# 32-row score tiles on compact keys, second-layer projections in the first attention, and re-split loads in a two-layer transformer kernel

## What was changed

Scores contract over the 32 rows of their head alone, pair n on row group n % 4 and into PSUM bank n % 4. Keys are kept once (`k0` [P, G, S], `k1` [P, C, S]), with no spreading DMA. The second layer's key and value projections go from the end of attention 0 to its start and middle. `ctxT`, `wk1`, `wv1` and the pack `r` get memory of their own, so that expert and down weights can be loaded earlier. Loads are cut and issued in another order and partly from other queues. The transposes of a pair use bank 4 + n % 2. The order table is new.

```diff
-S_RING, W_RING, WT_RING = 3, 3, 6
+S_RING, SM_RING, W_RING, WT_RING = RG, RG, 3, 6
-    "x": dict(mx_plus=2 * P, mx_minus=2 * P, wv0=C * D, vrow_a=D, vrow_b=D),
-    "r": dict(dv_plus=3 * P, dv_minus=3 * P, mxv_plus=2 * P, mxv_minus=2 * P),
+    "m": dict(mx_plus=2 * P, mx_minus=2 * P),
+    "w": dict(wv0=C * D, vrow_a=D, vrow_b=D),
...
-    scores 13, probs_T 8, probs_T 9, weigh 1, band_T 0, probs_T 10, unload 1, probs_T 11
-    scores 14, sums 2, rel_v 0, weigh 2, inverse 2, out0 0, ffn_stats 0, probs_T 12
-    scores 15, keys1 0, ffn_in 0, probs_T 13, probs_T 14, unload 2, sums 3, router 0, probs_T 15, values1 0, experts 0, weigh 3, inverse 3
-    up 0, band_T 1, unload 3, up 1, rel_v 1, up 2, out0 1, up 3, gelu 0, ffn_stats 1
+    keys1 0
+    scores 0
...
+    scores 7, values1 0, probs_T 2, sums 0, probs_T 3
+    scores 8
+    scores 9, inverse 0
+    scores 10, unload 0
+    scores 11, weigh 0, sums 1, probs_T 4, probs_T 5
+    scores 12
+    scores 13, probs_T 6, probs_T 7
+    scores 14
+    scores 15, inverse 1, weigh 1, band_T 0, unload 1, sums 2, probs_T 8, probs_T 9, rel_v 0
+    probs_T 10, sums 3, probs_T 11, out0 0, inverse 2, weigh 2, unload 2, probs_T 12, ffn_stats 0
+    probs_T 13, probs_T 14, probs_T 15, ffn_in 0, band_T 1, router 0, weigh 3, unload 3, inverse 3
+    experts 0, rel_v 1, up 0, out0 1, up 1, ffn_stats 1, up 2, ffn_in 1, gelu 0
...
-    up 12, gelu 2, gelu 3, l1_q 0, up 13, up 14
-    scores 16, up 15
-    scores 17, down 2
-    scores 18, ffn_out 1, l1_stats 1, down 3, probs_T 16, probs_T 17, probs_T 18
+    up 12, l1_q 0, up 13, up 14, up 15, gelu 3
+    scores 16
+    scores 17
+    scores 18
+    scores 19, down 2, ffn_out 1, down 3, probs_T 16, probs_T 17
...
@@ SyncE queue, start
-            for n in ("k", "c"):
+            zero_scratch(0)
+            for n in ("c", "k", "m"):
                 load_pack(n)
             sp.dma_start(const_mem[:, P:], consts[:, P:]).then_inc(const_loaded, 16)
-            load_pack("x")
+            zero_scratch(1)
+            for n in ("w", "v"):
+                load_pack(n)
...
-            load_pack("v")
             load_pack("r")
-            sp.dma_start(late_mem[:, :], late).then_inc(late_loaded, 16)
@@ SyncE queue, the weights' way through DRAM
+                    def band_back(half):
+                        sp.wait_ge(w_written[t], 16 * RG * (half + 1))
+                        sp.dma_start(band[:, t, half, :, :].rearrange("p j h -> p (j h)"), ...
+                    if half == 1:
+                        band_back(0)
                     sp.wait_ge(exped, RG * (u + 1))
                     for g, queries, keys in windows(t, MARGIN - key0[t]):
                         sp.dma_start(window(w_scr[t], g, half, 1), probs0[t][queries, half:half + 1, keys, :]...
-                    sp.wait_ge(w_written[t], 16 * RG * (half + 1))
-                    sp.dma_start(band[:, t, half, :, :].rearrange("p j h -> p (j h)"), ...
-                    if u == 2 * T - 1:
-                        sp.wait_ge(k1_ready, 1)
-                        sp.wait_ge(k1_zeroed, 1)
-                        for r in range(RG):
-                            own = slice(ROWS * r, ROWS * (r + 1))
-                            sp.dma_start(k1[own, r, :, :], k1_plain[own, :, :]).then_inc(k1_spread, 16)
+                    if half == 1:
+                        band_back(1)
@@ GpSimd
+            pool.wait_ge(rel_loaded[0], 16 * RG)
+            for e in range(2, E):
+                load_expert(e)
+            pool.wait_ge(v0_ready, 1)
+            pool.wait_ge(k0_ready[1], 2)
+            for e in range(2):
+                load_expert(e)
+            pool.dma_start(late_mem[:, 0:LATE_FIRST], late[:, 0:LATE_FIRST]).then_inc(late_loaded[0], 16)
+            pool.dma_start(rows[:, 0, :], rows_in[0:D].partition_broadcast(P)).then_inc(rows_loaded[0], 16)
...
-            load_expert(0)
-            pool.wait_ge(w_written[0], 16 * RG * C)
-            pool.dma_start(rows[:, :, :].rearrange("p r d -> p (r d)"), ...
-            for e in range(1, E):
-                load_expert(e)
+            pool.wait_ge(band_loaded[0], 16 * C)
+            pool.dma_start(wf, wf_in.rearrange("(i p) d -> p i d", p=P)).then_inc(wf_loaded, 16)
+            pool.dma_start(rows[:, 1:, :].rearrange("p r d -> p (r d)"), ...
+            pool.dma_start(late_mem[:, LATE_FIRST:], late[:, LATE_FIRST:]).then_inc(late_loaded[1], 16)
@@ ScalarE: the band goes out from here (before: SyncE); keys 2 and 3
+                act.dma_start(skewed(e_scr[t]), band[:, t, :, :, :].rearrange("p o j h -> p o (j h)")).then_inc(band_written[t], 16)
...
-            for r in range(RG):
-                own = slice(ROWS * r, ROWS * (r + 1))
-                for g in range(2, G):
-                    A.activation(k0[own, r, g, :], chunks(bank(K0_BANK[1]))[own, g - 2, :], ACT.Identity, bias=setup("bk")[own, g:g + 1])...
+            for g in range(2, G):
+                A.activation(k0[:, g, :], chunks(bank(K0_BANK[1]))[:, g - 2, :], ACT.Identity, bias=setup("bk")[:, g:g + 1])...
@@ VectorE: keys 0 and 1
-                    for r in range(RG):
-                        own = slice(ROWS * r, ROWS * (r + 1))
-                        V.tensor_tensor(k0[own, r, 0:2, :], chunks(bank(K0_BANK[0]))[own, :, :], step_bk[own, :, :], ALU.add)...
+                    V.tensor_tensor(k0[:, 0:2, :], chunks(bank(K0_BANK[0])), step_bk, ALU.add).then_inc(k0_ready[0], 1)
@@ TensorE: scores
+                    own = slice(n % RG * ROWS, (n % RG + 1) * ROWS)
                     for i, h in enumerate(heads_of(n)):
                         if a < T:
-                            q, k = q0[:, h // RG, of_tile(u)], k0[:, h % RG, h // RG, :]
+                            q, k = q0[own, h // RG, of_tile(u)], k0[own, h // RG, :]
                         else:
-                            q, k = q1[:, u, h % 2, h // H8, :], k1[:, h % H8 // 2, h // H8, 0:nk]
+                            q, k = q1[own, u, h % 2, h // H8, :], k1[own, h // H8, 0:nk]
                         ins = TE.matmul(bank(n % S_RING)[:, i * S:i * S + nk], q, k, start=True, stop=True)
```

More of the change, by code:

```diff
@@ L62 @@
     "c": dict(ctxT=C * S),
+    "r": dict(dv_plus=3 * P, dv_minus=3 * P, mxv_plus=2 * P, mxv_minus=2 * P),
     "v": dict(wk1=C * D, wv1=C * D),
 }
-LATE_PACK = dict(wo0=C * D, wq1=C * D, wo1=C * D, wb=C * D, wr=C * E)
+LATE_PACK = dict(wo0=C * D, wr=C * E, wq1=C * D, wo1=C * D, wb=C * D)
+LATE_FIRST = C * D + C * E
 CONSTS = dict(ident=P, mask_q=S, step_k=S, step_v=T * STEPS, tail_mask=JB - BAND, parity=2, firsts=E)
@@ L105 @@
 ORDER_TABLE = """
+    keys1 0
     scores 0
-    scores 1, values0 0
-    scores 2, probs_T 0
+    scores 1
+    scores 2, values0 0
     scores 3
-    scores 4, sums 0
+    scores 4, probs_T 0, probs_T 1
     scores 5
-    scores 6, probs_T 1, probs_T 2, probs_T 3
-    scores 7, inverse 0, probs_T 4, probs_T 5, weigh 0, probs_T 6, sums 1
+    scores 6
+    scores 7, values1 0, probs_T 2, sums 0, probs_T 3
     scores 8
-    scores 9, inverse 1, probs_T 7
+    scores 9, inverse 0
     scores 10, unload 0
-    scores 11
+    scores 11, weigh 0, sums 1, probs_T 4, probs_T 5
@@ L118 @@
     scores 12
-    scores 13, probs_T 8, probs_T 9, weigh 1, band_T 0, probs_T 10, unload 1, probs_T 11
-    scores 14, sums 2, rel_v 0, weigh 2, inverse 2, out0 0, ffn_stats 0, probs_T 12
-    scores 15, keys1 0, ffn_in 0, probs_T 13, probs_T 14, unload 2, sums 3, router 0, probs_T 15, values1 0, experts 0, weigh 3, inverse 3
-    up 0, band_T 1, unload 3, up 1, rel_v 1, up 2, out0 1, up 3, gelu 0, ffn_stats 1
-    up 4, ffn_in 1, up 5, router 1, up 6, experts 1, ffn_out 0, up 7, down 0, l1_stats 0
@@ new lines @@
+    probs_T 10, sums 3, probs_T 11, out0 0, inverse 2, weigh 2, unload 2, probs_T 12, ffn_stats 0
+    probs_T 13, probs_T 14, probs_T 15, ffn_in 0, band_T 1, router 0, weigh 3, unload 3, inverse 3
+    experts 0, rel_v 1, up 0, out0 1, up 1, ffn_stats 1, up 2, ffn_in 1, gelu 0
+    up 3, router 1, up 4, experts 1, gelu 1, gelu 2, up 5, up 6, up 7
+    down 0, down 1, up 8, up 9, up 10, up 11, ffn_out 0, l1_stats 0, l1_in 0
+    up 12, l1_q 0, up 13, up 14, up 15, gelu 3
+    scores 16
+    scores 17
@@ L135 @@
+    scores 18
+    scores 19, down 2, ffn_out 1, down 3, probs_T 16, probs_T 17
+    scores 20, l1_stats 1, probs_T 18, probs_T 19
+    scores 21
+    scores 22, weigh 4, l1_in 1, sums 4, inverse 4, unload 4
+    scores 23, probs_T 20, probs_T 21, l1_q 1, probs_T 22, probs_T 23, sums 5
+    scores 24
     scores 25
-    scores 26, inverse 5
-    scores 27, unload 5, probs_T 24, sums 6, weigh 5, probs_T 25
+    scores 26
+    scores 27, inverse 5, unload 5, sums 6, weigh 5, probs_T 24, probs_T 25
@@ L138 @@
     scores 28
[L139 to L142, removed]
+    scores 29, probs_T 26, probs_T 27
+    scores 30
+    scores 31, inverse 6, out1 0, unload 6, weigh 6, probs_T 28, probs_T 29, x3_stats 0, sums 7
```

(133 more changed lines are left out.)

45 lines of the change are left out of this document (16 added, 29 removed).

## The program it belongs to

```python
x = x + L0_xattn(layernorm(x), ctx)    # 16 heads of 16; logits = q k^T + q . rel_k[clip(j-i)], out = w v + w . rel_v[clip(j-i)]
x = x + L0_ffn(layernorm(x))           # router picks 1 of 4 experts (256 -> 1024), exact gelu, Wo (1024 -> 256), + x, layernorm
x = x + L1_xattn(layernorm(x), ctx)    # 16 heads of 16, causal and masked, scale 1/4
x = x + L1_ffn(layernorm(x))           # one 256x256 product, weights ternary, activations on 8 bits
# keys and values of both attentions come from ctx alone: k = ctx Wk^T + bk, v = ctx Wv^T + bv
```

## The kernel as it stood

| | |
|---|---|
| median of 3 runs | 156.75 us (154.59 to 167.15) |
| profiled execution, its own time | 155.17 us |
| its span on the slowest core (core 1) | 152.9 us (cores 145.4 to 152.9) |
| mean granted TensorE clock of the cores | 0.925 to 0.977 of full |
| PE busy | 128.1 us, 84% |
| PE weight loads | 112.2 us, 73% |
| DVE busy | 80.9 us, 53% |
| ACT busy | 61.9 us, 40% |
| POOL busy | 36.3 us, 24% |
| HBM read | 13.01 MB |

### One profiled run, no edit

How to read it: one execution, slowest core, us unless ns; L and a number is a source line. 1 busy time by engine, 2 the same in 40 slices (tenths; PEclk the granted TensorE clock), 3 DMA queues, 4 the chain that set the end, 5 groups by cost and what they waited for, 6 DMA issues and landing times.

```text
span 152.9 us, 2835 instructions; the slowest of 8 cores (145.4 to 152.9 us)
## 1 busy us (share of the span) xinstructions
PE 128.1 (84%) x994; PEld 112.2 (73%) x994; DVE 80.9 (53%) x326; ACT 61.9 (40%) x181; POOL 36.3 (24%) x49
## 2 busy tenths in 40 slices
PE   7499898929898059989999999999999959999722
PEld 7297686827786059878899998899998739896400
DVE  5512677883599225475403323071522688769783
ACT  3213139983468613353040201002008757798200
POOL 6699920005000516250000520013000120000110
PEclk9956999995999758999999999999999999999975
DMA  6699495898554299944200053000000000000001
GB/s 93 189 263 291 133 219 118 153 298 268 134 214 139 13 254 343 423 175 114 71 4 2 0 159 116 4 0 0 4 0 0 0 0 0 4 4 0 4 0 69
DMA packets 7625, 16.34 MB, mean 107 GB/s; under 512 B 1724, under 2 KB 3900, under 8 KB 7484
## 3 DMA queue, kind: packets, MB, share of 16 engines
q1 hardware_dynamic: 5964, 10.14, 25.8%
q0 software_dynamic: 1504, 5.90, 11.6%
q10 hardware_dynamic: 144, 0.13, 0.2%
HBM read 13.01 MB, written 2.87 MB: 104 GB/s over the span
## 4 chain that ended last, share of the span: by engine, by line
PE 36%; DMA 24%; DVE 14%; ACT 10%; issue 9%; SPq 5%; POOL 1%; DVEq 0%; ACTq 0%
PE PS L821 23%; DMA w_scr<-w 7%; DMA const_mem<-in_consts 6%; ACT rel L549 5%; PE PS L1007 5%; DMA wf_mem<-in_wf 4%; ACT w L549 3%; DMA rel<-e_scr 3%; SPq L407 3%; DVE sm L671 3%; PE PS L898 2%; DMA band<-w_scr 2%; DMA e_scr<-band 2%; PE PS L925 2%; PE PS L961 1%
## 5 line engine op out<-in xcount | busy, mean ns | idle before, releaser
L549 ACT ACTIVATE rel<-sm,mx 128x256 f32<-128x256 f32 (+1 forms) x48 | 24.8, 549 | 12.2 <-DVE mx L671 12.2
L431 POOL TENSOR_TENSOR rs<-rs,minus_half 128x1 f32<-128x1 f32 x10 | 5.9, 594 | 72.3 <-DVE rs L601 72.1
L671 DVE CUSTOM_DVE_ANT_0 sm<-PS,rel 128x256 f32<-128x256 f32 x32 | 18.0, 611 | 3.0 <-issue 3.0
L898 PE MATMUL PS<-k,q 128*128 128x256 f32 x64 | 16.5, 400 | 0.4 <-DVE mx L671 0.4
L821 PE MATMUL PS<-w,w_mem 128*128 128x128 f32 x128 | 15.9, 278 | 0.0
L821 PE MATMUL PS<-rel,w_mem 128*128 128x128 f32 x128 | 15.7, 278 | 0.0
L821 PEld LDWEIGHTS PS<-rel,w_mem 128*128 128x128 f32 x128 | 14.9, 192 | 0.4
L821 PEld LDWEIGHTS PS<-w,w_mem 128*128 128x128 f32 x128 | 14.9, 192 | 0.2
L898 PEld LDWEIGHTS PS<-k,q 128*128 128x128 f32 x64 | 12.3, 204 | 2.3 <-DVE mx L671 0.8
L925 PE MATMUL PS<-const_mem,rel 128*128 128x128 f32 x80 | 12.7, 292 | 1.1 <-ACT wt L509 1.0
L671 DVE CUSTOM_DVE_ANT_0 sm<-PS,mask_add 128x256 f32<-128x256 f32 (+1 forms) x32 | 9.8, 352 | 7.1 <-issue 6.2
(11 more groups left out here) (157 smaller groups left out, 216.1 us busy)
## 6 DMA issues: line engine op xcount, KB each, us to landing
w_mem<-in_w POOLq DMA_DIRECT2D x4, 1024.0 KB, 11.0
rel<-e_scr SPq DMA_DIRECT2D x8, 158.0 KB, 3.6
late_mem<-in_late SPq DMA_DIRECT2D x1, 1028.0 KB, 11.1
wf_mem<-in_wf POOLq DMA_DIRECT2D x1, 1024.0 KB, 6.2
w_mem<-in_pack_x SPq DMA_DIRECT2D x1, 768.0 KB, 10.4
e_scr<-band SPq DMA_DIRECT2D x2, 384.0 KB, 3.3
band<-w_scr SPq DMA_DIRECT2D x4, 192.0 KB, 2.9
w_mem<-in_pack_r SPq DMA_DIRECT2D x1, 640.0 KB, 8.7
```

The lines of the kernel that those rows point to most:

```text
L431: Gp.tensor_tensor(rs[:, n:n + 1], rs[:, n:n + 1], minus_half[:, :], ALU.pow).then_inc(rs_ready, 1)
L549: ins = A.activation(dst, sm[:, n % S_RING, i, 0:nk], ACT.Exp, bias=mx[:, a, h:h + 1], scale=-1.0, accum_out=sums[:, a, h:h + 1])
L671: ins = V.tensor_tensor_reduce(out=sm[:, n % S_RING, i, 0:nk], in0=bank(n % S_RING)[:, i * S:i * S + nk], in1=added, scale=1.0, scalar=3.0 ...
L898: ins = TE.matmul(bank(n % S_RING)[:, i * S:i * S + nk], q, k, start=True, stop=True)
```

## Measured

The edit cost 3.8% of the run time.

The changed kernel is slower: 160.46 us median (158.93 to 161.07, 4 runs) against 155.93 us for the kernel before on the same chip. The ratio is 1.038, 95% interval 1.029 to 1.048; medians are over all runs and ratios over the fast ones alone (in some runs cores of one die have a lower granted clock, whatever the kernel), so the two needn't agree. The forecast was 5 us faster.

A forecast was written before the change was run, and what follows sets the result against it. Exponentials on ScalarE were taken to pace attention 0, and TensorE to be the limit from about 55 to 118 us. Terms 3.5 + 1 + 1 - 1 + 0.5 = 5 us off 156.75 gave about 151.5 us, range 146 to 157.5.

The forecast's parts named there:

- The chain into the full stretch: Weight writes (6.38 us) and readback (3.42 us) before TensorE saturates at about 55 us: 1 us gained; fewer fillers charged 1 us.
- 3.5 us of projections leave a saturated stretch: Second-layer value and key projections leave about 55 to 118 us for where TensorE idles: together about 3.5 us off.
- Scores on 32 rows shorten little, nothing net: ScalarE's exponentials pace attention 0, so 32-row scores shorten little; pairs leaving the saturated stretch count nothing net.
- The last attention gains 0.5 us: Last attention alternates between VectorE, ScalarE and their handovers; with TensorE lighter, 0.5 us gained.
- First scores 1 us earlier: At the start, splitting loads and replacing twelve small key copies by three instructions brings first scores 1 us forward.
- "Weight writes ahead of the readback": On the sync queue: the order stays as it was, so it gains nothing.
- The strongest way to the other side: Lower TensorE clock in both attentions, early expert loads delaying bias windows and weight writes: 161 us; slower by over 2%, 0.14.

## Afterwards

### Why the prediction was wrong

The direction was wrong: 5 us off were forecast (the terms give 151.75 us, rounded to 151.5), and 3.8% (1.029 to 1.048) came on top.

**Main cause.** The load of the down weights, the remaining rows and the late pack, 2.3 MB together, now starts when the first tile's band is back, at 53 to 55 us. That is just when the second tile's last weights are written to DRAM. That write then takes 8.2 to 10.2 us over the cores, where it took 1.8 to 3.1 us before, and the new order table puts the second tile's band transposes ahead of the first tile's router, so TensorE and with it the whole feed-forward wait for it. With these loads alone held back until the weights are written, the longest wait for that write fell from 9.7 to 1.5 us, the first tile's experts started at 70.1 instead of 75.3 us, and the kernel took 153.28 us, 0.995 of the kernel before (0.990 to 1.001), where the full change stands at 1.038.

The traces also show what this wait hid. From the first tile's band to the last down products the kernel before takes 65.3 us, the changed one 65.2 us, and with the loads held back it is 60.7 us: what the change gained there, the wait took away. The net loss then comes from the two ends: the first tile's band is masked 2.9 us later (2.0 us with the loads held), and from the last down products to the output it takes 3.3 us more. Replacing the 32-row score products by full-row ones brought these 3.3 us back, and cost 2.1 us before them.

The Trainium skill, page "DMA: Bandwidth & Descriptors", section "Issuing engines are not separate DMA queues", says that transfers started by different engines run on the same 16 DMA engines and interleave. This trace agrees: the loads were issued by GpSimd, the write by SyncE.

Point by point:

- *The chain into the full stretch (weight writes, readback, band, router) gains 1 us, less 1 us for fewer fillers.* This is the step that failed most. I followed only the first tile's write and readback, because that was where the chain ran in the kernel before. The second tile's band came at 70.1 us there too, hidden behind an up product. I read where `band_T 0` went in the new table, and not that `band_T 1` had moved ahead of the router. From the first tile's band to the experts it took 17.2 us before and 21.5 us after; I had counted on no change.
- *3.5 us of projections leave a saturated stretch.* They did leave, and the size was about right, but the late write hid it. From the first tile's band to the first down product it took 39.4 us before, 40.8 us in the changed kernel and 36.2 us with the loads held back, 3.2 us less than before. Nothing of it shows up to the experts (17.2 us before and with the loads held), since the new order also does the second tile's band transposes in that part. Two pairs of scores left the stretch too, and no run separates them from the projections.
- *Scores on 32 rows shorten little, nothing net.* Wrong: they cost time. In the kernel before, 32-row scores alone gave a ratio of 1.049. In the changed kernel full-row scores gave 1.021 instead of 1.038.
- *The last attention gains 0.5 us.* From the last down products to the output it took 29.6 us before and 32.9 us after. With full-row scores it took 29.4 us, so this is the 32-row tiles' doing. The granted clock in that part was 0.97 before, 0.84 in the changed kernel and 1.00 with full rows (medians of the cores).
- *First scores 1 us earlier.* They came 2.2 us later (25.6 against 23.4 us). On core 0 the constants landed at 14.2 instead of 13.6 us, the band write took 3.52 instead of 3.00 us, and the windows 5.58 instead of 4.76 us. Part of it may be scatter: two other executions with the start of the kernel before had them at 22.2 and 22.6 us, and all five with the new start at 24.4 to 25.6 us. Nothing was run on this; that the value and second-layer weights, now queued ahead of the windows, are the reason is a guess.
- *"Weight writes ahead of the readback" does nothing.* Right: the sync queue has the same order, write, readback, write, readback, in both chains.
- *The strongest way to the other side*, 161 us by a lower clock and early expert loads beside the first tile's transfers, had the time and half of the mechanism. The clock did fall in both attentions. The loads that did harm were not the experts' but the down weights', one tile later.

What 32-row tiles cost is in part a matter of how they come. Timeline of core 5 in the changed kernel, one, two and four pairs together, and for comparison one full-row pair of the kernel before:

```profile
119.71 1.12 PE L894 MATMUL PS<-k,w 32*128 32x256 f32 x4
...
122.20 1.14 PE L894 MATMUL PS<-k,w 32*128 32x256 f32 x8
```

```profile
114.09 1.17 PE L894 MATMUL PS<-k,w 32*128 32x256 f32 x16
```

```profile
106.36 1.03 PE L898 MATMUL PS<-k,w 128*128 128x256 f32 x4
```

At full clock four pairs on four row groups take as long as one. But a pair by itself takes longer than a full-row one, 1.12 against 1.03 us. The Trainium skill, page "TensorE: Matmul & The Clock Gate", section "Measured speedup vs the span model", has 3.07 times for four row tiles of 512 columns. In the burst of four this trace shows 4 x 1.12 / 1.17 = 3.8 times, for two pairs 2 x 1.12 / 1.14 = 2.0 times, and for a pair alone nothing. Of the 32 pairs of each core 4 came alone in the changed kernel, and about 13 in the kernel before with 32-row scores.

What stays open: how much of the 32-row tiles' cost is the lower clock and how much the change of shape between 32 and 128 rows. The records at full clock speak for the clock, by an estimate: a pair alone loses 0.1 to 0.2 us (1.12 against 1.03, or against 4 x 0.226 where full-row records follow each other), so 13 such pairs lose at most 3 us of the about 7 that the kernel before lost with 32-row scores, while a pair at the lower level took 2.07 instead of 1.13 us. Against it stands that adding a full-row product per pair brought the mean clock from about 0.89 back to 0.94, yet the ratio rose from 1.049 to 1.150; but that added 26 us of work to TensorE, and in the last attention the clock stayed at 0.86. Why TensorE was granted less with 32 rows at the same busy time isn't shown.

### What to carry to other kernels

When a change reorders a static table, list for each wait that moved what now stands behind it on the in-order engine, for every tile, and look up in the trace when the awaited transfer lands: a late transfer that was hidden shows nowhere on the old critical chain. A bulk load should be released by the end of the small latency-bound transfers, not by the first of them: one semaphore was worth 4% here. Row tiles paid here only where several row groups were ready together, and the granted clock fell with them: compare the clock of each stretch, not only the records at full clock, before counting them as a gain. And a stage that comes out even may hide a gain and a loss of the same size: here 4.6 us each.

### What the runs showed of the hardware

- On core 0 from 36 to 48 us, with TensorE busy 11.69 of 12 us, its granted clock was 0.64 when the scores used 32 rows, and 0.93 at 11.19 us busy when they used all 128. In the changed kernel, full-row scores on the same order brought the mean clock from 0.86 to 0.90 up to 0.93 to 0.95.
- A 32-row matmul record of 256 columns lasts 374 ns at full clock (median), a full-row one 380 ns; at the lower level up to 792 ns. A pair of them took 1.13 us at a granted clock of 1.00 and 2.07 us at 0.50. Six records with two changes of shape between 128 and 32 rows took 1.58 to 1.69 us where six of one shape take 1.36.
- A write of 79 KB landed in 1.8 to 2.0 us with the loads held back and in 8.2 to 10.2 us beside 2.3 MB of loads (last write of the second tile, eight cores each).
